# A GNN layer on one core: V turned in another PSUM bank, maxima scanned ahead of sums, the edge residual on VectorE, a halved end, and a new order of the calls

## The chip, the core and the metric

The kernel runs on one core of a Trainium2 chip, in float32 nearly throughout. A core has TensorE (matmul, written PE in the profile, its weight loads PEld), VectorE (DVE), ScalarE (ACT), GpSimd (POOL), and SyncE (SP), which here issues DMAs. The metric is the device time of one execution in microseconds (us); lower is better.

## The reference

There are 100000 nodes with 64 channels and 25000 edges, sorted by destination. The core of what is computed (the rows are normalised and clipped first, h = max(layernorm(x), 0), and the layer's result is added to x):

```
m = h @ weight[0]
x_i, x_j, ea = m[dst] * ew, m[src] * ew, (edge_attr[:, :3] @ W_e + b_e) * ew
e = concat([x_i, x_j, ea]) @ W_pre + b_pre
mean, mn, mx, std = segment mean, min, max and deviation of e over dst
out = concat([m, agg, agg * amp, agg * amp * att]) @ W_post + b_post
gi, gh = out @ W_ih.T + b_ih, h @ W_hh.T + b_hh
r, z = sigmoid(i_r + h_r), sigmoid(i_z + h_z)
n = tanh(i_n + r * h_n)
result = x + (1 - z) * n + z * h
```

A node without edges has constant aggregates, so every row first gets a dense result, and the rows that end a run of edges are written over it.

## The kernel before

The work goes in 25 blocks. A block has 4096 rows (128 partitions x 32 groups, four chunks of 512 columns after two rows are turned side by side) and 1024 edges (eight tiles of 128, two halves). The last block has two chunks and four tiles. Step i handles three blocks at once: the rows and the messages of block i, the aggregates and gates of the edges of p = i - 1 (post, edge gates, mix), and the statistics and scalings of n = i + 1. Every engine has its own `step(i)`, a list of calls written out by hand, and runs it in order; counting semaphores join them. So the order of the calls in the four lists is the schedule.

Rows of one chunk c: ScalarE scales eight groups (scale_rows, XN), TensorE turns them into PSUM bank TIN (rows_in), ScalarE takes them to HT (take_h), TensorE makes four gates in GATE (gates), ScalarE makes SR (gate_r) and z (gate_z), VectorE makes T, U (reset_n L647, input_n L656), ScalarE NN (gate_n), VectorE ZH and ZN (keep_old L665, take_new L672), TensorE turns their sum back into TOUT (rows_out), VectorE adds X into OUT (add_x L683), and SP stores OUT when all chunks are there.

Edges: GpSimd gathers two rows per edge (gather L440, 16 calls per block, one block in the step before it is used), VectorE takes statistics (edge_stats L585), centres (L594), weights them to V (weighted L631). TensorE turns V by tiles into EP (turn_v), ScalarE takes it to VTS (take_v), TensorE makes messages in EP (messages L1392), ScalarE copies them and squares them to H. VectorE scans sums S (L699) and maxima MX (L702, read from EP and held minimum and maximum together), multiplies the sums to MST (means L711), subtracts the squares of ScalarE (variances L716, L721), ScalarE takes roots with two table loads around them. TensorE's post (L1401, L1402) reads MST and MX into EP; VectorE scales and sums it to HO (L726, L730); turn_ho, take_ho and edge_gates (L1424) follow, then RZ, TG and UG (L735, L740), NG, and the mix DG (L745 to L756). GpSimd adds the gathered x to it (finish L450, RES) and scatters the rows (L455, 8 calls per block), when SP has seen the dense store of the block land (blocks_final). SP also saves RES of each block (park).

The PSUM banks TIN, TOUT, GATE (four) and EP (two) take up all eight. EP serves in turn V, messages, post, HO and the edge gates.

## Time and profile before

| what | us |
|---|---|
| time, median of 3 runs | 935.93 (935.56 to 935.96) |
| the profiled execution | 935.87, span 934.0 |
| VectorE (DVE) busy | 840.4, 90% of the span |
| TensorE (PE) busy | 805.1, 86% |
| ScalarE (ACT) busy | 779.0, 83% |
| GpSimd (POOL) busy | 659.9, 71% |

Read first the busy time of a repeated stretch, then each engine's instructions in order of time. A row of the order of time has the start, the duration, the engine, the line, the operation with what it writes and reads, and in brackets how long the engine sat idle before it and who ended that. An operation that is ready may start a little before its predecessor ends, so what an operation costs its engine is the distance from its start to the next start.

### The profile page before, as it was taken

What the parts mean: (1) busy time and instruction counts of PE and PEld (TensorE: products, weight loads), DVE (VectorE), ACT (ScalarE), POOL (GpSimd) and SP (SyncE); (2) the same over time, 40 slices, a digit from 0 to 9 for tenths busy, and PEclk for the clock granted to TensorE, in tenths of its full rate; (3) what the DMA queues carried; (4) which work ended last, traced back from release to release, by engine and by line L of the source; (5) the groups of instructions that cost most, each with busy time, mean ns of one, the idle gap of its engine ahead of it and who ended that gap; (6) DMA issues with size and microseconds to landing.
All of it is one profiled execution on the core that took longest, in us unless ns stands there. A gap on an engine that the chain in (4) does not pass through costs nothing. (4 is left out here: it accounts for less than half of the span.)

```text
span 934.0 us, 13455 instructions
## 1 busy us (share of the span) xinstructions
PE 805.1 (86%) x3753; PEld 503.3 (54%) x3801; DVE 840.4 (90%) x1694; ACT 779.0 (83%) x1618; POOL 659.9 (71%) x641
## 2 busy tenths in 40 slices
PE   3838889999999999999999999999999999999970
PEld 2424565565565565565565565565565565565650
DVE  6887999999999999999999999999999999999860
ACT  3886888988988988988988988988988988989850
POOL 7787477777777777777777777777777777762144
PEclk9969999999999999999999999999999999999995
DMA  4723254254254254254354354254254354352210
GB/s 156 193 83 120 77 188 127 90 186 127 93 188 129 92 189 128 94 190 128 97 188 129 96 188 128 100 185 129 99 186 128 100 186 128 100 183 89 101 74 25
DMA packets 46220, 121.77 MB, mean 130 GB/s; under 512 B 14790, under 2 KB 17932, under 8 KB 40130
## 3 DMA queue, kind: packets, MB, share of 16 engines
q1 hardware_dynamic: 26894, 102.01, 31.8%
q0 software_dynamic: 18816, 18.07, 8.1%
q10 hardware_dynamic: 436, 0.83, 0.2%
q8 instruction: 31, 0.51, 0.2%
q14 instruction: 43, 0.35, 0.1%
HBM read 82.24 MB, written 39.86 MB: 131 GB/s over the span
## 5 line engine op out<-in xcount | busy, mean ns | idle before, releaser
L440 POOL DMA_INDIRECT XG<-in_x,GIDX x392 | 405.7, 1035 | 120.2 <-issue 112.7
L1361 PE MATMUL GATE<-HT,DW 128*128 128x512 f32 x784 | 368.5, 608 | 17.9 <-ACT HT L1061 16.1
L1061 ACT ACTIVATE XN<-X,SHIFT,RSTD 128x64 f32<-128x64 f32 x784 | 270.2, 434 | 4.7 <-DVE SHIFT L618 4.1
L455 POOL DMA_INDIRECT out<-RES,FIRST_SIDX x196 | 211.3, 1078 | 73.0 <-issue 58.3
L1361 PEld LDWEIGHTS GATE<-HT,DW 128*128 128x128 f32 x784 | 138.7, 192 | 174.6 <-issue 97.3
L1061 ACT ACTIVATE NN<-U,DB 128x512 f32<-128x512 f32 x98 | 71.1, 726 | 66.8 <-DVE U L656 66.6
L1424 PE MATMUL EP<-SW,HOT 128*128 128x256 f32 x384 | 98.5, 379 | 1.2
L606 DVE BATCH_NORM_STATS2 STATS<-X 128x6 f32<-128x128 f32 x392 | 85.9, 285 | 6.4 <-DMA X<-in_x 6.4
L1370 PE MATMUL TOUT<-ID,ZH 128*128 128x128 f32 x392 | 60.6, 277 | 29.3 <-DVE OUT L683 29.3
L647 DVE SCALAR_TENSOR_TENSOR T<-GATE,DB,SR 128x512 f32<-128x512 f32 x98 | 73.1, 746 | 12.7 <-ACT SR L1061 11.4
L1370 PEld LDWEIGHTS TOUT<-ID,ZH 128*128 128x128 f32 x392 | 45.3, 141 | 71.5 <-issue 66.7
L1424 PEld LDWEIGHTS EP<-SW,HOT 128*128 128x128 f32 x384 | 73.2, 191 | 13.4 <-issue 0.3
L450 POOL TENSOR_TENSOR RES<-DG,XG 128x512 f32<-128x512 f32 (+1 forms) x25 | 31.1, 1246 | 69.6 <-DVE DG L756 69.6
L1061 ACT ACT_TABLE_LOAD x57 | 73.1, 1283 | 4.0 <-issue 3.1
L656 DVE TENSOR_TENSOR U<-T,GATE 128x512 f32<-128x512 f32 x98 | 67.2, 685 | 9.0 <-DVE T L647 1.0
L1401 PE MATMUL EP<-ROWP,MST 128*128 128x128 f32 x384 | 74.8, 276 | 0.0
L1402 PE MATMUL EP<-ROWP,MX 128*128 128x128 f32 x384 | 74.2, 275 | 0.0
L1061 ACT ACTIVATE GATE<-GATE,DB 128x512 f32<-128x512 f32 x98 | 63.6, 649 | 6.0 <-PE GATE L1361 5.4
L672 DVE SCALAR_TENSOR_TENSOR ZN<-GATE,NN 128x512 f32<-128x512 f32 x98 | 67.0, 684 | 1.4 <-ACT NN L1061 1.4
L699 DVE TENSOR_TENSOR_SCAN S<-SEG,S,H 128x512 f32<-128x512 f32 x48 | 61.1, 1272 | 7.5 <-ACT H L1061 7.3
L1061 ACT ACTIVATE SR<-GATE,DB 128x512 f32<-128x512 f32 x98 | 66.8, 681 | 1.2 <-PE GATE L1361 0.9
L665 DVE TENSOR_TENSOR ZH<-HT,GATE 128x512 f32<-128x512 f32 x98 | 66.5, 678 | 0.3 <-ACT GATE L1061 0.3
(193 smaller groups left out, 1350.9 us busy)
## 6 DMA issues: line engine op xcount, KB each, us to landing
SEG<-seg_rows SPq DMA_DIRECT2D x25, 1536.0 KB
out<-OUT SPq DMA_DIRECT2D x24, 1024.0 KB, 5.0
X<-in_x SPq DMA_DIRECT2D x23, 1024.0 KB
parked<-RES SPq DMA_DIRECT2D x25, 256.0 KB
XG<-in_x,GIDX POOLq DMA_INDIRECT x392
out<-RES,FIRST_SIDX POOLq DMA_INDIRECT x196
ATT<-attr_rows SPq DMA_DIRECT2D x75, 30.0 KB
X<-in_x SPq DMA_DIRECT2D x3, 512.0 KB, 8.1
```

Of the source, the lines that this page charges most:

```text
L440: pool.indirect_dma_start(XG[b.slot][:, t, w, :], None, x, bass.IndirectOffsetOnAxis(GIDX[:, at:at + 1], 0)).then_inc(gathered[b.slot], 16)
L455: pool.indirect_dma_start(out, bass.IndirectOffsetOnAxis(index[:, at + t:at + t + 1], 0), results[:, t, :], None, bounds_check=bound, oob_ ...
L606: last = dve.bn_stats(STATS[:, k, :, :].rearrange("p w k -> p (w k)"), X[b.par][:, 2 * k:2 * k + 2, :].rearrange("p g c -> p c g"))
L647: making("t", stt(T[:, :], GATE[:, 2, :], DB[:, 2:3], SR[c % 2][:, :], ALU.add, ALU.mult))
L656: tt(U[c % 2][:, :], T[:, :], GATE[:, 3, :], ALU.add).then_inc(q["t_u"], 1)
L672: stt(ZN[c % 2][:, :], GATE[:, 1, :], 1.0, NN[c % 2][:, :], ALU.subtract, ALU.mult, reverse0=True)\
L1061: return act.activation(out_, in_, func, **kw)
L1361: mm(GATE[:, g, :], DW[:, g, :], HT[c % 2][:, :], start=True, stop=True).then_inc(q["gates_done"], 1)
L1370: last = mm(TOUT[:, P * k:P * k + P], part[c % 2][:, P * k:P * k + P], ID[:, :], is_transpose=True, start=part is ZH and k == 0, stop=part ...
L1401: mm(to[:, t, :], sums_of(b)[:, cols], OW1[:, 0:P], start=True, stop=False)
L1402: last = mm(to[:, t, :], MX[b.par][:, cols], OW2[:, 0:P], start=False, stop=True)
L1424: last = mm(to[:, t, :], HOT[:, cols], SW[:, :], start=False, stop=t % 2 == 1, skip_group_check=True)
```

## The change

V is turned into bank TIN, half by half, and no longer into EP; every turning into TIN now waits for all copies out of it. `scan` is split into `scan_max` and `scan_sum`; the means wait for the sums, post for the maxima and the copy of the messages. The residual add moves from GpSimd (`finish`) to VectorE (`edge_residual`). In the last step the mix of block 23 is made in halves, each with its own residual, and the scatters of the last two blocks go by halves. The lists of calls of VectorE, ScalarE and TensorE are reordered, in the repeated step and in the first blocks; GpSimd's loses `finish`.

```diff
             def load_segments(b):
...
+                wait(sp, q["scan_done"], b.times(2))
                 wait(sp, q["means_ready"], b.times(1))
...
             def scatter(b, final=False, tiles=TILES):
-                pool.wait_ge(q["res_done"], b.times(1, 1))
...
+                    for h in range(tiles // TH):
+                        pool.wait_ge(q["res_halves"], 2 * (b.off - BLOCKS + 2) + h + 1)
+                        rows_to_out(FIRST_SIDX, TILES * b.off + TH * h, RES[b.par][:, TH * h:TH * h + TH, :], scattered[b.par], TH)
...
-                if ends:
-                    finish(i.next(-2))
...
             def means(i):
-                dve.wait_ge(q["scan_done"], i.times(2, halves_of(i)))
+                dve.wait_ge(q["sums_scanned"], i.times(2, halves_of(i)))
...
+            def edge_residual(b, tiles=TILES):
+                t = slice(0, tiles)
+                if b.j is not None or b.off > 1:
+                    dve.wait_ge(scattered[b.par], b.next(-2).pair(16 * TILES))
+                    dve.wait_ge(q["parked_rows"], b.times(16, -16))
+                after("dg")
+                tt(RES[b.par][:, t, :], DG[:, t, :], XG[b.slot][:, t, 0, :], ALU.add).then_inc(q["res_done"], 1)
...
+            def turned_copied():
+                if rows_turned[0]:
+                    pe.wait_ge(q["td_copied"], rows_turned[0])
+                if halves_turned[0]:
+                    pe.wait_ge(q["vt_copied"], halves_turned[0])
...
-            def turn_v(i):
+            def turn_v(i, h):
+                if h >= halves_of(i):
+                    return
                 pe.wait_ge(q["norm_done"], i.times(1, 1))
-                wait(pe, q["gru_u"], i.next(-2).times(2, 2))
-                tiles_turned(V, q["vt_done"], tiles_of(i))
+                turned_copied()
+                halves_turned[0] += 1
+                for t in range(TH):
+                    last = tr(TIN[:, P * t:P * t + P], V[:, TH * h + t, :], ID[:, :])
+                last.then_inc(q["vt_done"], 1)
...
             def messages(i, h, of=EP):
...
-                pe.wait_ge(q["vt_copied"], i.times(2, halves_of(i)))
+                wait(pe, q["gru_u"], i.next(-2).times(2, 2))
+                pe.wait_ge(q["vt_copied"], i.times(2, h + 1))
...
             def post(b, scans, tiles=TILES, to=EPT):
...
+                    pe.wait_ge(q["qk_evac"], scans.times(2, halves_of(scans)))
                     pe.wait_ge(q["scan_done"], scans.times(2, halves_of(scans)))
```

The new order of the repeated step, one list per engine (p = i - 1, n = i + 1):

- VectorE: edge_stats(n), add_x(p, 3), reset_n(i, 0), keep_old(i, 0), keep_h(i), input_n(i, 0), scan_sum(i, 0), scan_max(i, 0), take_new(i, 0), scan_max(i, 1), scan_sum(i, 1), reset_n(i, 1), keep_old(i, 1), row_stats(n, 0), input_n(i, 1), means(i), take_new(i, 1), post_scaled(p), variances(i), post_sum(p), variances_up(i), row_stats(n, 1 to 3), reset_n(i, 2), keep_old(i, 2), input_n(i, 2), rstd(n), add_x(i, 0), shifts(n), edge_reset_n(p, 0), weights(n), edge_input_n(p, 0), reset_n(i, 3), centre_edges(n), take_new(i, 2), weighted(n), edge_reset_n(p, 1), add_x(i, 1), input_n(i, 3), edge_input_n(p, 1), keep_old(i, 3), add_x(i, 2), edge_mix_less(p), take_new(i, 3), edge_mix_times(p), edge_mix_plus(p), edge_residual(p).
- ScalarE: messages(i, 0), take_h(i, 1), messages(i, 1), gate_n(i, 0), scale_rows(i, 2), gate_r(i, 1), gate_z(i, 1), scale_rows(i, 3), take_h(i, 2), gate_n(i, 1), squares_of_means(i), gate_r(i, 2), gate_z(i, 2), take_h(i, 3), take_ho(p), roots(i), edge_gates_rz(p, 0), gate_r(i, 3), gate_n(i, 2), scale_rows(n, 0), edge_gates_rz(p, 1), edge_gate_n(p, 0), gate_z(i, 3), take_h(n, 0), gate_n(i, 3), edge_gate_n(p, 1), scale_rows(n, 1), gate_z(n, 0), take_v(n, 0), gate_r(n, 0), take_v(n, 1).
- TensorE: messages(i, 0), rows_in(i, 1), messages(i, 1), gates(i, 1), rows_in(i, 2), post(p, i), gates(i, 2), rows_in(i, 3), turn_ho(p), rows_out(i, 0), edge_gates(p, 0), gates(i, 3, (0, 2)), rows_out(i, 1), edge_gates(p, 1), gates(i, 3, (3, 1)), rows_in(n, 0), rows_out(i, 2), gates(n, 0, (0, 2)), turn_v(n, 0), gates(n, 0, (3, 1)), rows_out(i, 3), turn_v(n, 1).

In the first block add_x(b0, 2) comes ahead of the scans, both maxima ahead of both sums, and the amplitudes behind weighted(b1). In the last step VectorE's tail is:

```diff
                 add_x(i, 0)
+                mix_half(p, 0)
                 edge_reset_n(p, 1)
                 edge_input_n(p, 1)
                 post_scaled(i, LAST_TILES, LAST_POST)
                 post_sum(i, LAST_TILES, LAST_POST)
                 add_x(i, 1)
-                edge_mix_less(p)
-                edge_mix_times(p)
-                edge_mix_plus(p)
+                mix_half(p, 1)
                 edge_reset_n(i, 0, LAST_GATES)
                 edge_input_n(i, 0, LAST_GATES)
-                edge_mix_less(i, LAST_TILES)
-                edge_mix_times(i, LAST_TILES)
-                edge_mix_plus(i, LAST_TILES)
+                mix_half(i, 0)
```

## Rows read from the trace of the kernel before

**Rows 1.** Busy time of each engine in one repeated step, clock, DMA share.
```profile
400.00:435.00 35.00, 32.29 (x153) 20.20 (x154) 33.32 (x67) 31.13 (x67) 26.53 (x26) 1.00 0.43 138
```

**Rows 2.** VectorE in order of time: first operation of step 2 and of step 24.
```profile
113.64 0.74 DVE L647 SCALAR_TENSOR_TENSOR T<-GATE,DB,SR 128x512 f32<-128x512 f32 x1
...
882.71 0.75 DVE L647 SCALAR_TENSOR_TENSOR T<-GATE,DB,SR 128x512 f32<-128x512 f32 x1
```

**Rows 3.** GpSimd in order of time: a middle step and the end.
```profile
463.16 1.26 POOL L450 TENSOR_TENSOR RES<-DG,XG 128x512 f32<-128x512 f32 x1 [1.20 <-DVE DG L756]
...
889.64 1.01 POOL L455 DMA_INDIRECT out<-RES,FIRST_SIDX  x1 [6.09 <-SPq L372]
...
907.06 1.26 POOL L450 TENSOR_TENSOR RES<-DG,XG 128x512 f32<-128x512 f32 x1 [7.42 <-DVE DG L756]
...
923.41 0.97 POOL L455 DMA_INDIRECT out<-RES,FIRST_SIDX  x1 [0.30 <-issue]
```

**Rows 4.** VectorE in order of time, second half of a middle step.
```profile
455.85 0.42 DVE L735 TENSOR_TENSOR TG<-EP,RZ 128x256 f32<-128x256 f32 x1
...
457.24 1.22 DVE L631 SCALAR_TENSOR_TENSOR V<-EC,RW 128x1024 f32<-128x1024 f32 x1
458.38 0.74 DVE L647 SCALAR_TENSOR_TENSOR T<-GATE,DB,SR 128x512 f32<-128x512 f32 x1
...
462.99 0.68 DVE L683 TENSOR_TENSOR OUT<-X,TOUT 128x512 f32<-128x512 f32 x1
```

**Rows 5.** VectorE in order of time, around the variances of the same step.
```profile
444.20 0.67 DVE L730 TENSOR_TENSOR HO<-T,EP 128x512 f32<-128x512 f32 x1
...
447.88 1.22 DVE L716 TENSOR_TENSOR MST<-MST,M 64x1024 f32<-64x1024 f32 x1 [0.42 <-ACT M L1061]
449.13 0.69 DVE L656 TENSOR_TENSOR U<-T,GATE 128x512 f32<-128x512 f32 x1
```

**Rows 6.** ScalarE in order of time, the same step.
```profile
433.92 2.76 ACT L1061 ACTIVATE XN<-X,SHIFT,RSTD 128x64 f32<-128x64 f32 x8
...
446.79 1.06 ACT L1061 ACTIVATE M<-MST 64x1024 f32<-64x1024 f32 x1
...
450.59 1.28 ACT L1061 ACT_TABLE_LOAD   x1
...
464.80 0.66 ACT L1061 ACTIVATE GATE<-GATE,DB 128x512 f32<-128x512 f32 x1
465.37 0.74 ACT L1061 ACTIVATE NN<-U,DB 128x512 f32<-128x512 f32 x1
465.99 1.20 ACT L1061 ACTIVATE H<-EP 64x512 f32<-64x512 f32 x2
467.21 0.60 ACT L1061 ACTIVATE HT<-TIN 128x512 f32<-128x512 f32 x1
```

**Rows 7.** TensorE in order of time, the same step.
```profile
440.59 0.39 PE L1402 MATMUL EP<-ROWP,MX 128*128 128x128 f32 x2
...
455.02 1.88 PE L1361 MATMUL GATE<-HT,DW 128*128 128x512 f32 x4
...
464.71 1.02 PE L1392 MATMUL EP<-VTS,QW 128*128 128x512 f32 x2
```

**Rows 8.** GpSimd in order of time: the last gather of block 2.
```profile
77.36 0.95 POOL L440 DMA_INDIRECT XG<-in_x,GIDX  x1 [0.30 <-issue]
```

**Rows 9.** VectorE in order of time: first row statistics of block 2.
```profile
90.00 0.88 DVE L606 BATCH_NORM_STATS2 STATS<-X 128x6 f32<-128x128 f32 x4 [1.26 <-DMA X<-in_x]
```

**Rows 10.** SP's queue in order of time: store, loads of X.
```profile
75.81 0.37 SPq L377 DMA_DIRECT2D out<-OUT  x1
...
82.64 0.43 SPq L352 DMA_DIRECT2D X<-in_x  x1
...
431.16 0.43 SPq L352 DMA_DIRECT2D X<-in_x  x1
```

**Rows 11.** Busy time in a quarter of a us; second last is the DMA share.
```profile
439.25:439.50 0.25, 0.25 (x5) 0.25 (x4) 0.25 (x3) 0.00 (x0) 0.09 (x1) 1.00 0.48 172
```

More of the change, by code:

```diff
@@ L696, in scan @@
                 before = EB - 1 if h == 0 else HALF - 1
[L697 removed]
                 m0 = -BIG if first else MX[i.par if h else 1 - i.par][:, before:before + 1]
[L699 to L700 removed]
+                dve.wait_ge(q["qk_evac"], i.times(2, h + 1))
                 wait(dve, q["scan_done"], i.times(2, h))
@@ L703, in scan, with scan_sum @@
                     .then_inc(q["scan_done"], 1)
+            def scan_sum(i, h):
+                if h >= halves_of(i):
+                    return
+                cols = slice(HALF * h, HALF * h + HALF)
+                first = h == 0 and i.j is None and i.off == 0
+                before = EB - 1 if h == 0 else HALF - 1
+                s0 = 0.0 if first else S[:, before:before + 1]
+                dve.wait_ge(q["seg_loaded"], i.times(16, 16))
+                dve.wait_ge(q["qk_evac"], i.times(2, h + 1))
+                wait(dve, q["sums_scanned"], i.times(2, h))
+                dve.tensor_tensor_scan(S[:, cols], KEEP_B[:, cols], H[:, cols], s0, ALU.mult, ALU.add)\
+                    .then_inc(q["sums_scanned"], 1)
             def means(i):
-                dve.wait_ge(q["scan_done"], i.times(2, halves_of(i)))
+                dve.wait_ge(q["sums_scanned"], i.times(2, halves_of(i)))
                 if chunks_of(i) == CHUNKS:
@@ L780, in step @@
                     post_scaled(p)
+                variances(i)
+                if old:
+                    post_sum(p)
+                variances_up(i)
                 if new:
                     row_stats(n, 1)
-                if old:
-                    post_sum(p)
-                means(i)
-                if new:
-                    row_stats(n, 2)
-                reset_n(i, 2)
-                variances(i)
-                input_n(i, 2)
-                variances_up(i)
+                    row_stats(n, 2)
+                    row_stats(n, 3)
+                reset_n(i, 2)
+                keep_old(i, 2)
+                input_n(i, 2)
+                if new:
+                    rstd(n)
+                add_x(i, 0)
+                if new:
+                    shifts(n)
                 if old:
                     edge_reset_n(p, 0)
-                keep_old(i, 2)
-                if old:
-                    edge_input_n(p, 0)
-                if new:
-                    row_stats(n, 3)
-                add_x(i, 0)
-                if new:
-                    centre_edges(n)
-                    rstd(n)
-                    shifts(n)
-                take_new(i, 2)
                 if new:
@@ L807, in step @@
                 if old:
-                    edge_reset_n(p, 1)
-                    edge_input_n(p, 1)
-                add_x(i, 1)
+                    edge_input_n(p, 0)
+                reset_n(i, 3)
+                if new:
+                    centre_edges(n)
+                take_new(i, 2)
                 if new:
                     weighted(n)
-                reset_n(i, 3)
+                if old:
+                    edge_reset_n(p, 1)
+                add_x(i, 1)
                 input_n(i, 3)
+                if old:
+                    edge_input_n(p, 1)
                 keep_old(i, 3)
+                add_x(i, 2)
                 if old:
                     edge_mix_less(p)
-                    edge_mix_times(p)
                 take_new(i, 3)
                 if old:
+                    edge_mix_times(p)
                     edge_mix_plus(p)
-                add_x(i, 2)
+                    edge_residual(p)
             def zeros():
@@ L1020, in _, with mix_half @@
                 step(At(None, k))
+            def mix_half(b, h):
+                tiles = slice(TH * h, TH * h + TH)
+                dve.wait_ge(q["tanh_g"], b.times(2, h + 1))
+                dve.wait_ge(q["res_done"], BLOCKS - 2)
+                making("dg", tt(DG[:, tiles, :], HO[b.par][:, tiles, 0:C], NG[:, tiles, :], ALU.subtract))
+                after("dg")
+                making("dg", tt(DG[:, tiles, :], DG[:, tiles, :], RZ[:, tiles, C:P], ALU.mult))
+                after("dg")
+                making("dg", tt(DG[:, tiles, :], DG[:, tiles, :], NG[:, tiles, :], ALU.add))
+                dve.wait_ge(scattered[b.par], b.next(-2).pair(16 * TILES))
+                dve.wait_ge(q["parked_rows"], b.times(16, -16))
+                after("dg")
+                tt(RES[b.par][:, tiles, :], DG[:, tiles, :], XG[b.slot][:, tiles, 0, :], ALU.add).then_inc(q["res_halves"], 1)
             def last_step(i, p):
@@ L1029, in last_step @@
                 post_sum(p)
-                scan(i, 0, TOUT)
+                scan_max(i, 0, TOUT)
+                scan_sum(i, 0)
                 means(i)
@@ L1162, in messages @@
                 act.wait_ge(q["qk_done"], i.times(2, h + 1))
-                wait(act, q["scan_done"], i.next(-1).times(2, h + 1))
+                wait(act, q["sums_scanned"], i.next(-1).times(2, h + 1))
                 cols = slice(HALF * h, HALF * h + HALF)
@@ L1268, in _ @@
             squares_of_means(b0)
+            take_h(b1, 0)
             scale_rows(b1, 1)
```

147 lines of the change are left out of this document (81 added, 66 removed).

## Prediction, made before the changed kernel was run

> **What bounds the kernel now.** I read the busy time of one repeated step first, then VectorE's order of time, then ScalarE's, TensorE's, GpSimd's and the queue's. A middle step takes 35.00 us, and in it VectorE is busy 33.3, TensorE 32.3, ScalarE 31.1 and GpSimd 26.5 at the full granted clock [rows 1]. No engine is far below the others, so what matters is less the work than who waits for whom. From the first operation of step 2 (113.64) to that of the last step (882.71) [rows 2] lie 22 steps in 769.07 us, 34.96 each. Ahead of them are 113.64 us of tables and first blocks, behind them 51.3 us of end. These three parts are the sum: 113.6 + 769.1 + 51.3 = 934.0, the span; the profiled run took 935.87, 1.87 more, and it lies at the median of 935.93.
>
> **Part 1, the residual add.** It leaves GpSimd, where RES takes 1.26 us and 0.27 to the next issue, after 1.20 idle [rows 3]. GpSimd's own pass over 16 gathers and 8 scatters is then 35.00 - 1.20 - 1.26 - 0.27 = 32.3 us. On VectorE the add is one more operation of 512 columns. These take 0.68, and a successor that does not depend starts 0.08 before the end (1.22 long, 1.14 to the next, [rows 4]), so 0.60. VectorE's load becomes 33.3 + 0.6 = 33.9 us per step. That is the floor of every order of calls.
>
> **Part 2, the order.** I lay the new order out with spacings of the old trace and look for the closed ring of waits. All spacings are start to start. It begins at `means(i)`, which must not overwrite MST before `post(p, i)` has read it.
>
> Leg A, means to `edge_reset_n(p, 0)`. Means 1.14, take_new 0.60, post_scaled 0.71, then the variances at +2.45. The 0.71 is 0.60 and a hold: after the 64-partition subtract the next operation starts 1.25 later [rows 5], where operations of 1024 columns otherwise give way after 1.14 [rows 4]. The squares on ScalarE, 1.06 long [rows 6], start at 1.26 and end at 2.32, so VectorE is just the later one. The new order has four such changes per step, the old three. Variances 1.25: post_sum at 3.70. From post_sum's start over TensorE's turning and ScalarE's two copies to the next free ScalarE slot are 2.59 us (444.20 in [rows 5] to 446.79 in [rows 6]): 6.29. The roots with their two table loads, then the sigmoid of the first gates to TG, took 450.59 [rows 6] to 455.85 [rows 4] = 5.26, of which one sigmoid of 0.59 now comes later: 4.67. Leg A is **10.96**.
>
> Leg B, edge_reset_n(p, 0) to `add_x(i, 1)`. The two short operations 0.79 (they and one of 0.60 make 1.39, [rows 4]), reset_n 0.66 (0.74 long, less 0.08, [rows 4]), centre 1.14, take_new 0.60, weighted 1.14, edge_reset 0.34: **4.67**. ScalarE's second sigmoid would release the last of them at almost the same moment, 0.02 later or earlier.
>
> Leg C, add_x(i, 1) to the sigmoid gate_z(n, 0). The add frees TOUT and TensorE turns 8 parts: 1.72 from the add (462.99, [rows 4]) to the next matmul (464.71, [rows 7]). Then two gates of n, 4 x 0.43 = 1.72; the first half of V, 0.44; two more gates with their latency 1.88 [rows 7]; 0.06 to ScalarE: **5.82**. The second of them needs take_new(i, 3), which is earlier.
>
> Leg D, gate_z(n, 0) to means. Sigmoid 0.57; copy of V's first half 0.59 and 0.05 to TensorE, since the second half now goes into the same bank; its four transposes 0.49; TensorE's message to ScalarE 1.28 (464.71 in [rows 7] to 465.99 in [rows 6]); messages 1.22, copy 0.50, messages 1.22, tanh 0.62 [rows 6]; then scaling of rows, turning and all of post: 433.92 [rows 6] to 440.59 + 0.39 [rows 7] = 7.06, and 0.04. In all 0.57 + 0.64 + 0.49 + 1.28 + 1.22 + 0.50 + 1.22 + 0.62 + 7.10 = 13.64, with every handover rounded up by a hundredth or less; I take **13.60**.
>
> Ring: 10.96 + 4.67 + 5.82 + 13.60 = **35.05 us** for a step. VectorE then waits some 0.8 us at means and 0.4 at the first edge_reset_n. The old waits (for the squares, for SR, after T) go, and these two are what is late next: the added residual costs nothing by itself, and costs up to 0.60 a step if that slack were gone. 22 x 35.05 = 771.1, against 769.1: **+2.0 us**. Scanning the maxima first is already in it: post waits for both maxima only, and those end at 8.9 us of the step, before the row turning ahead of it.
>
> A page speaks against this. The Trainium skill, "VectorE: DVE Perf Modes", section "The DRAIN you can't avoid", says that the next operation does not start until the pipe is empty; [rows 4] has a start 0.08 before the end, so the measurement decides. The same page, section "Two Vector instructions with no wait between them", says an operation is held until all before it have finished when its first input or its output starts in another quadrant than the last; the 1.25 of [rows 5] agrees. By the first rule the added residual would take 0.68 of VectorE instead of 0.60, by the second the four changes of the new order cost 0.11 each against three now: either moves VectorE's floor by 0.1 us a step and leaves the ring.
>
> **Part 3, the first steps.** edge_stats(n) moves to the head of step(i). In step(b1) it wants the last gather of block 2, issued at 77.36 and 0.95 long [rows 8]. The landing is not in a row; I take 1.1 after that (bounds 0 and 3), so 79.4. Queued behind it on VectorE is `add_x(b0, 3)`, for which SP waits before it stores block 0 and loads X of block 2. 1.6 for the statistics and 0.68 give a store at 81.7, against 75.81. X's issue (82.64) is 6.83 us behind that store [rows 10], through the small cell of the late flags, and the end of VectorE's wait (90.00, [rows 9]) 7.36 more. So `row_stats(b2, 0)` starts at 95.9. From there 1.40 to means, 10.96 + 4.67 to add_x(i, 1), 5.98 for the ten operations after (six of 0.60, one of 0.34, the two dependent ones 0.72 each, the residual 0.60), and 0.9 for the flags: step 2 starts at 119.8, not 113.64: **+6.2 us**. The moved amplitudes save some us ahead of step 1, but they end in the same wait for gathers, so I put them at nothing; without that cover they would give 1 to 3.
>
> **Part 4, the end.** In the last step the whole queue of scatters is serial on GpSimd. Now scatters of block 22 begin 6.93 us after the step's start (889.64), block 23 has its RES at 24.35 (907.06) and the last issue is at 923.41 + 0.97 [rows 3], 41.7 after. In the new order the first sigmoid is late by 1.6, add_x(p, 3) comes at 3.0 instead of 1.5, and the scatters start at 8.5. The four rows of the first half of block 23 are ready near 18.5 (mix_half(p, 0) lies in VectorE's wait for RZ), so 20 scatters follow each other at 1.28: last start 32.8, 0.97 long, and 0.5 for waits between parts: 34.3. The stretch behind the last scatter, 9.6 us, I keep. 43.9 against 51.3: **-7.4 us**, with bounds of -5 (halves ready late) and -9.
>
> **What hides.** The gathers of a block are issued in the step before: 32.3 + 1.1 = 33.4 after res_done, and the step is 35.05, so 1.6 spare. X of the next block: issued at 431.16 [rows 10], and the DMA engines were still half busy at 439.4 [rows 11], so 8.4 after issue. In the new step it is issued at 2.7 and asked for at 11.2: it lands at 11.1. A later landing is first eaten by the 0.8 of the means. SP's new wait for scan_done is met before means_ready. The extra waits on qk_evac hold no one, since the maximum scan behind them waits for it too. The residual waits for scatters and the park of two blocks back, both half a step old.
>
> **The sum.** 119.8 + 771.1 + 43.9 = 934.8, and 1.87: **936.7 us**, 0.8 above the profiled 935.87. A tenth of a us in the ring is 2.2 us. About 0.2% is what a measurement of this kernel can tell from no change.
>
> **The rivals.** (a) The ring is looser than laid out: one edge of it is not binding, as leg D's copies or the roots begin earlier, and a step takes 34.6. For it: 25 handovers, each rounded up a little, and VectorE's floor of 33.9 leaves room. Against: every spacing is from a row. 119.8 + 761.2 + 43.9 + 1.87 = 926.8. (b) No ring at all, VectorE bound at 34.0 with GpSimd close: 119.8 + 748 + 43.9 + 1.87 = 913.6. Against: the chain means, squares, turning, roots. (c) **Slower**: ScalarE's leg takes over. edge_reset_n(p, 1) waits for a sigmoid behind scale_rows(n, 0), and the two are within 0.02. The eight scalings took 2.76 where I used 2.66; if ScalarE starts that stretch 0.3 later, the step is 35.35 and the time 943.3. It decides as soon as the sigmoid ends later than 15.3 us after means. (d) X lands over 9.9 us after its issue; 11 us would cost 1.1 a step, 961. (e) The halved end does not help since stores still gate the scatters: the forecast plus 5, 941.7.
>
> **How the numbers follow.** Forecast 0.42 (own range 932 to 941), (a) 0.28, (b) 0.07, (c) 0.14, (d) 0.04, (e) 0.05. Range 922 to 945 leaves out (b) and (d) and some tails. Faster is (a), (b) and the low edge of the forecast, 0.38. The same is the middle of the forecast, 0.28; slower 0.34.
>
> **What would show it.** Step to step spacing of any VectorE line in the middle: 35.05, or 34.6, or 34.0. The wait of the means' line for TensorE's EP (0.8 us a step) and before TG on ScalarE's RZ (0.4). One wait of edge_stats on XG till 79.4, one of X till 95.9. At the end scatters without a gap. The forecast is wrong if means does not wait for post, or if step 1 does not wait for gathers.

## The result, and the profile after

The changed kernel takes **942.37 us** (942.07 to 942.6, 4 runs) where the kernel before took 935.94 beside it (935.56 to 936.8, 4 runs): a ratio of 1.0062, with an interval of 1.0047 to 1.0077. It is slower by 6.4 us. The forecast was 936.7, which is no change, with faster (0.38) a little likelier than slower (0.34). The time lies in the wide range of 922 to 945 and just outside the forecast's own 932 to 941, and it went the less likely way. The profiled execution took 942.4 with a span of 940.6, against 934.0 before.

The profile page of the changed kernel, the span and the busy time of each engine:

```profile
span 940.6 us, 13589 instructions
...
PE 822.3 (87%) x3801; PEld 510.2 (54%) x3801; DVE 848.1 (90%) x1723; ACT 788.0 (84%) x1618; POOL 644.4 (69%) x616
```

The busy time of one repeated step, the columns as in [rows 1]:

```profile
400.00:435.00 35.00, 32.68 (x155) 20.23 (x154) 33.46 (x68) 31.32 (x66) 25.88 (x25) 1.00 0.44 138
```

In a 35 us stretch VectorE carries 33.46 instead of 33.32, since its part of the step has grown but so has the step; GpSimd has lost 0.65. The clock is the full one in both. Nothing in these two rows says why the kernel is slower. The waits do. VectorE's waits in the changed kernel: releaser, us in total, times, longest.

```profile
DVE MST L716 <- PE EP L1461: 15.6, 21, 0.9
DVE TG L740 <- ACT RZ L1092: 14.6, 26, 2.0
DVE STATS L601 <- DMA X<-in_x: 11.8, 5, 5.2
DVE STATS L580 <- DMA XG<-in_x,GIDX: 10.7, 3, 8.2
```

L716 is `means`, L740 `edge_reset_n`, L601 `row_stats`, L580 `edge_stats`. The first two are the two waits that the forecast named. The fourth is new: edge_stats had none before. VectorE in order of time: the statistics of step 1, the first operation of step 2, the corners of the ring in a middle step, the two late steps, and the residual ahead of the last step:

```profile
80.50 1.66 DVE L580 BATCH_NORM_STATS2 STATS<-XG 128x6 f32<-128x128 f32 x8 [8.24 <-DMA XG<-in_x,GIDX]
...
96.99 0.88 DVE L601 BATCH_NORM_STATS2 STATS<-X 128x6 f32<-128x128 f32 x4 [5.25 <-DMA X<-in_x]
...
121.20 1.66 DVE L580 BATCH_NORM_STATS2 STATS<-XG 128x6 f32<-128x128 f32 x8
...
415.86 1.22 DVE L716 TENSOR_TENSOR MST<-S,SEG 128x1024 f32<-128x1024 f32 x1 [0.83 <-PE EP L1461]
...
418.31 1.23 DVE L721 TENSOR_TENSOR MST<-MST,M 64x1024 f32<-64x1024 f32 x1
419.57 0.69 DVE L735 TENSOR_TENSOR HO<-T,EP 128x512 f32<-128x512 f32 x1
...
426.85 0.42 DVE L740 TENSOR_TENSOR TG<-EP,RZ 128x256 f32<-128x256 f32 x1 [0.42 <-ACT RZ L1092]
...
431.50 0.68 DVE L678 TENSOR_TENSOR OUT<-X,TOUT 128x512 f32<-128x512 f32 x1
...
451.05 1.23 DVE L716 TENSOR_TENSOR MST<-S,SEG 128x1024 f32<-128x1024 f32 x1 [0.84 <-PE EP L1461]
...
544.25 1.67 DVE L580 BATCH_NORM_STATS2 STATS<-XG 128x6 f32<-128x128 f32 x8 [1.00 <-DMA XG<-in_x,GIDX]
...
791.59 1.67 DVE L580 BATCH_NORM_STATS2 STATS<-XG 128x6 f32<-128x128 f32 x8 [1.41 <-DMA XG<-in_x,GIDX]
...
896.03 0.69 DVE L768 TENSOR_TENSOR RES<-DG,XG 128x512 f32<-128x512 f32 x1
```

Step 2 begins at 121.20, not 113.64 [rows 2]: **+7.6 us**. The last step can begin when the residual gives way, 0.6 after 896.03, so at 896.6; 22 steps in 775.4 against 769.1 is **+6.4**. From there to 940.6 are 44.0 against 51.3: **-7.3**. The sum, +6.7, is the 6.6 by which the spans differ. The end on GpSimd, first and last scatter of edge rows [rows 3]:

```profile
904.56 1.99 POOL L449 DMA_INDIRECT out<-RES,FIRST_SIDX  x1 [26.26 <-SPq L376]
...
930.35 0.98 POOL L449 DMA_INDIRECT out<-RES,FIRST_SIDX  x1 [0.31 <-issue]
```

| | forecast | measured |
|---|---|---|
| first steps | +6.2 | +7.6 |
| 22 middle steps | +2.0 | +6.4 |
| the end | -7.4 | -7.3 |
| sum | +0.8 | +6.7 |

From means to means is 451.05 - 415.86 = **35.19 us** in a regular step, where 35.05 was forecast. 22 x 0.14 is 3.1 of the 4.4 us by which the middle was missed. The other 1.3 lie around the two steps in which edge_stats waits for gathers, 1.00 and 1.41 us; the step behind each is 0.5 shorter (edge_stats to edge_stats 34.67 and 34.69), so that about half of the wait comes back.

### The profile page after: what moved, and what is told of

Read it like the earlier page. It is cut to its first block and busy times, and to the rows that moved or that the text cites. A ratio compares the mean times of both kernels' runs of the same rounds, so it can differ in the third digit from the quotient of the medians.

```text
span 940.6 us, 13589 instructions
## 1 busy us (share of the span) xinstructions
PE 822.3 (87%) x3801; PEld 510.2 (54%) x3801; DVE 848.1 (90%) x1723; ACT 788.0 (84%) x1618; POOL 644.4 (69%) x616
## 5 line engine op out<-in xcount | busy, mean ns | idle before, releaser
L444 POOL DMA_INDIRECT XG<-in_x,GIDX x392 | 417.5, 1065 | 179.9 <-issue 112.6
L1411 PE MATMUL GATE<-HT,DW 128*128 128x512 f32 x784 | 385.7, 616 | 33.9 <-ACT HT L1092 16.2
L449 POOL DMA_INDIRECT out<-RES,FIRST_SIDX x196 | 216.0, 1102 | 105.3 <-issue 59.2
L601 DVE BATCH_NORM_STATS2 STATS<-X 128x6 f32<-128x128 f32 x392 | 81.7, 282 | 12.5 <-DMA X<-in_x 11.8
L1400 PEld LDWEIGHTS TIN<-ID,XN 128*128 128x128 f32 x392 | 48.2, 143 | 65.2 <-issue 36.5
L1400 PE MATMUL TIN<-ID,XN 128*128 128x128 f32 x392 | 61.4, 280 | 10.2 <-ACT XN L1092 10.2
L1092 ACT ACTIVATE H<-EP 64x512 f32<-64x512 f32 x96 | 56.5, 588 | 14.0 <-PE EP L1449 11.0
```

Of the source, the lines that this page charges most:

```text
L444: pool.indirect_dma_start(XG[b.slot][:, t, w, :], None, x, bass.IndirectOffsetOnAxis(GIDX[:, at:at + 1], 0)).then_inc(gathered[b.slot], 16)
L449: pool.indirect_dma_start(out, bass.IndirectOffsetOnAxis(index[:, at + t:at + t + 1], 0), results[:, t, :], None, bounds_check=bound, oob_ ...
L601: last = dve.bn_stats(STATS[:, k, :, :].rearrange("p w k -> p (w k)"), X[b.par][:, 2 * k:2 * k + 2, :].rearrange("p g c -> p c g"))
L1092: return act.activation(out_, in_, func, **kw)
L1400: last = tr(TIN[:, P * k:P * k + P], XN[i.par][:, g:g + 2, :].rearrange("p g c -> p (g c)"), ID[:, :])
L1411: mm(GATE[:, g, :], DW[:, g, :], HT[c % 2][:, :], start=True, stop=True).then_inc(q["gates_done"], 1)
```

## The experiments

The questions were: is the ring of waits what sets the step, or is VectorE's sum of work (the theory of the ring says that work may be added in one place for nothing and in another at full price); what do the single parts of the change cost; and what do the two losses, first steps and ring, give back when they are mended. Every run has its own runs of the kernel before beside it, at 935.95 to 936.25.

**1. The same 0.60 us in two places.** An idle operation of 512 columns is added to each middle step, ahead of the means, or between edge_input_n(p, 0) and reset_n(i, 3).

The diff shows both places; delay_slack has the first, delay_ring the second.

```diff
+            def extra(b):
+                after("dg")
+                tt(DG[:, :, :], XG[b.slot][:, :, 0, :], XG[b.slot][:, :, 1, :], ALU.add)
...
                 input_n(i, 1)
+                if new and old and i.off > 1:
+                    extra(i)
                 means(i)
...
                     edge_input_n(p, 0)
+                if new and old and i.off > 1:
+                    extra(i)
                 reset_n(i, 3)
```

> The changed kernel with one idle operation of 512 columns more on VectorE in each of the 22 middle steps (0.60 us in the stream: it writes DG, which nobody reads before it is written again), put just ahead of the means, where VectorE waits 0.83 us for TensorE's post. Theory (the ring means, edge_reset_n(p, 0), add_x(i, 1), gate_z(n, 0), means sets the step): the operation is swallowed by that wait, which falls to about 0.23 us, the step stays at 35.2 us and the time at 942.4, within 1.5. Rival (VectorE's sum of work sets the step): 22 x 0.60 = 13.2 us more, 955.5.

> The same idle operation, 0.60 us, in the same 22 steps, but between edge_input_n(p, 0) and reset_n(i, 3), that is inside leg B of the ring (edge_reset_n(p, 0) to add_x(i, 1)), where VectorE waits for nobody. Theory of the ring: leg B becomes 5.25 instead of 4.65, the step 35.8, 22 x 0.60 = 13.2 us more, 955.5 (953 to 957), and the wait of the means grows from 0.83 us by less than that or stays. Rival (the ring runs through ScalarE and TensorE alone and add_x(i, 1) has room): no change, 942.4. VectorE's sum as the bound gives 955.5 here too; the run beside this one tells those two apart.

In the slack: 942.62 us (940.06 to 943.28), ratio 1.0054 (1.0034 to 1.0074), that is +0.25 us for 22 operations. In the ring: **952.68** (952.21 to 953.24), ratio 1.0176 (1.0155 to 1.0197). VectorE in order of time, the means with the operation ahead of them:

```profile
238.10 1.23 DVE L716 TENSOR_TENSOR MST<-S,SEG 128x1024 f32<-128x1024 f32 x1 [0.23 <-PE EP L1467]
...
273.29 1.22 DVE L716 TENSOR_TENSOR MST<-S,SEG 128x1024 f32<-128x1024 f32 x1 [0.23 <-PE EP L1467]
```

and with it inside leg B:

```profile
419.53 1.23 DVE L716 TENSOR_TENSOR MST<-S,SEG 128x1024 f32<-128x1024 f32 x1 [0.83 <-PE EP L1467]
...
455.32 1.23 DVE L716 TENSOR_TENSOR MST<-S,SEG 128x1024 f32<-128x1024 f32 x1 [0.84 <-PE EP L1467]
```

In the first the wait fell from 0.83 to 0.23 us, by the 0.60 put there, and the step stayed at 35.19. In the second the wait stayed at 0.83 and the step became 35.79. VectorE's sum of work is not what bounds the kernel: it is the same in both. The second run is 10.3 us slower than the changed kernel and not 13.2; its 21 steps from step 2 to step 23 take 751.25 us where the changed kernel's take 740.26, 11.0 more for 12.6, mostly because no late gather is left in it. Its last gather ends 3.0 us ahead of edge_stats, where it ends 1.8 ahead in the changed kernel: the step is 0.6 longer, and GpSimd's pass over its 24 calls happens to be 0.6 shorter (32.4 us, 406.40 to 438.84). Step 2 also begins 1.0 us earlier, at 120.17.

**2. The residual add.** It is left out for all blocks but the last two (the edges' result is then the mix without x), or moved from GpSimd to VectorE in the old order, with nothing else of the change.

```diff
# no_residual_add, to the changed kernel
-                making("dg", tt(DG[:, t, :], DG[:, t, :], NG[:, t, :], ALU.add))
...
-                tt(RES[b.par][:, t, :], DG[:, t, :], XG[b.slot][:, t, 0, :], ALU.add).then_inc(q["res_done"], 1)
+                tt(RES[b.par][:, t, :], DG[:, t, :], NG[:, t, :], ALU.add).then_inc(q["res_done"], 1)
# residual_alone, to the kernel before
-                if ends:
-                    finish(i.next(-2))
...
                     edge_mix_plus(p)
+                    edge_residual(p)
                 add_x(i, 2)
```

> The changed kernel without the residual add of blocks 0 to 22: edge_mix_plus writes RES itself, so the gathered x is not added to those edge rows. VectorE has one operation of 0.68 us less in each step, behind the ring's last VectorE operation and ahead of its wait for post. Theory (ring): a step stays at 35.19, VectorE's wait at means grows from 0.83 to 1.5; the time falls only by what the two late gathers and step 1 cost, to 941 us (939.5 to 942.5). Rival (VectorE's own work bounds the step): 0.72 us a step, 16 us in all, 926.

> The kernel before with one part of the change alone: the residual add of the edges on VectorE behind edge_mix_plus(p), none on GpSimd. If the old order too is a ring with slack at VectorE's head, the 0.60 us is eaten by its waits (1.7 us idle a step) and the time stays at 936 to 938; if the add lies on the path, it is up to 22 x 0.60 = 13.2 us more, 949. I expect most of the slack to be in front of the means and behind the squares, and the add to lie ahead of add_x(i, 2), so 940 (936 to 946).

Left out: 940.06 us (937.96 to 941.37), ratio 1.0041 (1.003 to 1.0052). The step stays at 35.19 (413.18 to 448.37 at the means). The means wait 0.92 us and not the 1.5 that was expected: the second reset_n now waits too, 0.32, and takes its share of the slack. In the profiled run step 2 begins 3.2 us earlier, at 117.97, so most of what the time gives back lies in the first steps. In the old order: **953.77** (952.23 to 955.37), ratio 1.019 (1.0163 to 1.0216), 17.7 us for one add, more than the 13.2 at which I had put the worst case. VectorE in order of time in that kernel:

```profile
433.46 0.69 DVE L746 TENSOR_TENSOR DG<-DG,RZ 128x512 f32<-128x512 f32 x1
434.07 0.69 DVE L668 SCALAR_TENSOR_TENSOR ZN<-GATE,NN 128x512 f32<-128x512 f32 x1
434.67 0.68 DVE L751 TENSOR_TENSOR DG<-DG,NG 128x512 f32<-128x512 f32 x1
435.48 0.69 DVE L759 TENSOR_TENSOR RES<-DG,XG 128x512 f32<-128x512 f32 x1
436.09 0.68 DVE L679 TENSOR_TENSOR OUT<-X,TOUT 128x512 f32<-128x512 f32 x1
```

The residual starts 0.81 after the sum that it reads and gives way after 0.61. An operation that needs nothing from its neighbour starts 0.60 behind it (434.07 to 434.67). So the add costs 0.61 and the 0.21 by which it stands back, 0.82 a step: the 21 steps take 752.68 us where they take 735.35, 0.83 each. No wait of the old order shrinks to make room for it. From 400 to 610 us VectorE waits for the squares, for SR and for H 2.5, 2.2 and 1.6 us in the kernel before and 2.6, 2.3 and 1.6 here.

What the 0.21 is made of shows in the changed kernel. The residuals of blocks 0 and 1 have no waits for scatters and park ahead of them (the `if` in `edge_residual`), those from block 2 on have. VectorE in order of time, blocks 1 and 2:

```profile
154.43 0.69 DVE L760 TENSOR_TENSOR DG<-DG,NG 128x512 f32<-128x512 f32 x1
155.16 0.69 DVE L768 TENSOR_TENSOR RES<-DG,XG 128x512 f32<-128x512 f32 x1
...
189.66 0.69 DVE L760 TENSOR_TENSOR DG<-DG,NG 128x512 f32<-128x512 f32 x1
190.48 0.69 DVE L768 TENSOR_TENSOR RES<-DG,XG 128x512 f32<-128x512 f32 x1
```

The spacing is 0.73 without the two waits and 0.82 with them, in every block after. Where the add is left out, the sum writes RES and carries the same two waits, and its spacing goes from 0.71 in the first two blocks to 0.81. So about 0.12 is the dependence on the operation ahead, which any such pair has (435.42 to 436.14 is 0.72), and 0.10 the two waits, though both had long been met.

In the new order the same pair stands 0.83 apart (436.14 and 436.97), and taking the add away leaves the step at 35.19, since the means behind it wait anyway. That is what the new order buys: it carries an operation that the old order could not.

**3. The halved end alone**, in the kernel before: mix_half for the last two blocks, each half with its residual on VectorE, and scatters by halves.

```diff
                 add_x(i, 0)
+                mix_half(p, 0)
                 edge_reset_n(p, 1)
...
-                edge_mix_less(p)
-                edge_mix_times(p)
-                edge_mix_plus(p)
+                mix_half(p, 1)
                 edge_reset_n(i, 0, LAST_GATES)
                 edge_input_n(i, 0, LAST_GATES)
-                edge_mix_less(i, LAST_TILES)
-                edge_mix_times(i, LAST_TILES)
-                edge_mix_plus(i, LAST_TILES)
+                mix_half(i, 0)
```

> The kernel before, with the halved end alone: residuals of blocks 23 and 24 on VectorE in halves, scatters of the last two blocks by halves. Theory (the serial scatters of the end wait for RES of block 23, 24.4 us into the last step, and now start on its first half): the last scatter ends 34.3 us after the last step's start instead of 41.7, and the time is 928.5 us (927.5 to 930.5). Rival (the stores of the dense blocks or the last block's gates hold the scatters): 931 to 935.

**929.76 us** (929.09 to 930.72), ratio 0.9933 (0.9916 to 0.9951). This part is worth 6.2 us by itself, and all of it lies in the end. GpSimd's first and last scatter of the end there:

```profile
889.01 1.01 POOL L458 DMA_INDIRECT out<-RES,FIRST_SIDX  x1 [5.58 <-SPq L375]
...
916.86 0.97 POOL L458 DMA_INDIRECT out<-RES,FIRST_SIDX  x1 [0.30 <-issue]
```

The last scatter is issued 6.5 us earlier than in [rows 3]. If these two parts simply add, the old order with the residual and the halved end would stand at 953.8 - 6.2 = 947.6; the changed kernel is at 942.4. By this estimate the new order and V's bank together bring 5 us, after the loss of the first steps. No run has the order or V's bank without the rest, so how the 5 us fall to the two is not shown.

**4. The order of the scans.** The second sum goes ahead of the second maximum again.

```diff
-                scan_max(i, 1)
                 scan_sum(i, 1)
+                scan_max(i, 1)
                 reset_n(i, 1)
```

> The changed kernel with one call put back: in step(i) the second sum is scanned ahead of the second maximum again, as in the old order (scan_sum(i, 1), then scan_max(i, 1)). The second maximum then ends 1.18 us later in VectorE's stream, 12.4 after the 402.4 of its step's start becomes 10.0 after instead of 8.8; TensorE's post, which waits for it and starts at 9.6 after today, starts some 0.5 us later, and so does means. Theory (post closes the ring): 0.4 to 0.6 us a step, 23 steps, 952 to 956, and the wait of means grows from 0.83 to about 1.3 us. Rival (the order of the scans is hidden by the wait of means and by the row turning ahead of post): 942.4, no change.

**953.0 us** (951.49 to 953.37), ratio 1.0171 (1.0155 to 1.0188). TensorE's first post matmul, then VectorE's means:

```profile
417.06 0.46 PE L1460 MATMUL EP<-ROWP,MST 128*128 128x128 f32 x2 [0.38 <-DVE MX L693]
```

```profile
420.98 1.22 DVE L716 TENSOR_TENSOR MST<-S,SEG 128x1024 f32<-128x1024 f32 x1 [1.45 <-PE EP L1461]
```

Post is now released by the maxima, the means wait 1.45 us, and a step takes 35.80, 0.61 more. Scanning the maxima first is an essential part: without it leg D ends 0.6 us later.

**5. The first repair: statistics of block 2 later in step 1.** In this step alone edge_stats(n) goes from the head to behind reset_n(i, 1).

```diff
                 p, n = i.next(-1), i.next()
-                if new:
+                early = i.off > 1
+                if new and early:
                     edge_stats(n)
...
                 reset_n(i, 1)
+                if new and not early:
+                    edge_stats(n)
                 keep_old(i, 1)
```

> The changed kernel, with VectorE's edge_stats(n) of step 1 alone moved from the head of the list to behind reset_n(i, 1); all other steps as changed. Theory (the first steps lose 7.6 us since VectorE waits 8.2 us for the last gather of block 2, and the store of block 0 and the load of X queue behind that wait): SP stores block 0 near 74 instead of 82.8, X of block 2 is there near 88 instead of 97.0, step 2 starts near 113.5 instead of 121.2, and the time is 934.9 us (933 to 937). Rival (the first steps are bound by ScalarE's and TensorE's chain anyway, as they were before): step 2 starts near 119 and the time is 940 or more.

**932.0 us** (930.86 to 932.39), ratio 0.9951 (0.9933 to 0.997): 10.4 less than the changed kernel, and 1 us under the expected 933 to 937. SP's queue of that kernel:

```profile
72.77 0.37 SPq L381 DMA_DIRECT2D out<-OUT  x1
...
78.68 0.43 SPq L353 DMA_DIRECT2D X<-in_x  x1
```

and of the changed one:

```profile
82.77 0.37 SPq L381 DMA_DIRECT2D out<-OUT  x1
...
88.43 0.43 SPq L353 DMA_DIRECT2D X<-in_x  x1
```

Store and load are 10 us earlier, edge_stats takes its rows at 85.58 without a wait, and step 2 begins at 111.38, 9.8 us earlier than in the changed kernel and 2.3 earlier than in the kernel before. So the chain gathers, edge_stats, add_x(b0, 3), store, X is the whole loss of the first steps and more. The middle steps are as they were, 35.19, and in none of them is a gather late.

**6. The second repair: V behind the gates.** TensorE turns V's first half behind all four gates of n, not between them.

```diff
                     gates(n, 0, (0, 2))
-                    turn_v(n, 0)
                     gates(n, 0, (3, 1))
+                    turn_v(n, 0)
```

> The changed kernel, with one call of TensorE's list moved: turn_v(n, 0) stands behind gates(n, 0, (3, 1)) instead of between the two pairs of gates. Theory (a step is the closed ring means, squares, turning, roots, edge_reset_n, add_x(i, 1), rows_out(i, 2), gates of n, gate_z(n, 0), copies of V, messages, scaling, post, means): the ring loses the 0.44 us of the turning, a step takes 34.75 instead of 35.19, held up to some 34.85 by GpSimd's gathers that end closer to VectorE's statistics; the time is 934.5 us (932 to 937). Rival (VectorE's own work bounds the step): no change, 942.4. VectorE's wait at means falls from 0.83 to about 0.4.

**929.82 us** (929.38 to 933.53), ratio 0.9943 (0.9923 to 0.9964), under the expected 932 to 937; the step of 34.75 and the wait of 0.4 came as expected. VectorE's means there:

```profile
410.72 1.23 DVE L716 TENSOR_TENSOR MST<-S,SEG 128x1024 f32<-128x1024 f32 x1 [0.40 <-PE EP L1461]
...
445.48 1.23 DVE L716 TENSOR_TENSOR MST<-S,SEG 128x1024 f32<-128x1024 f32 x1 [0.40 <-PE EP L1461]
```

A step takes 34.76 us, 0.43 less, which is the 0.44 of four transposes that leg C carried; the means' wait shrinks by the same 0.43, from 0.83. In the changed kernel ScalarE's sigmoid waits for the last gate, and V's turning, which stands ahead of that gate, is not yet wanted by anyone. It stood in the ring. 22 x 0.43 is 9.5 us; the rest of the 12.5 is step 2, which begins 1.7 us earlier (119.52), and the late gathers, of which one of 0.23 us is left.

**7. Both repairs.**

> The changed kernel with both repairs: the statistics of block 2 taken later in step 1 (first steps 9.8 us shorter by its own run), and V's first half turned behind all four gates of n instead of between them (a step of 34.76 instead of 35.2 us). If the two are independent: 929.8 - 9.8 = 920.0 (918.5 to 922). Rival: with step 2 starting earlier and steps of 34.76, GpSimd (33.1 us for its pass, then up to 1.8 for the landing) is late in some steps, which gives back 1 to 5 us: 921 to 925.

**923.63 us** (921.72 to 925.95), ratio 0.9857 (0.9833 to 0.988): 18.7 us less than the changed kernel and 12.5 less than the one before, the fastest of all runs here. It is 4.2 above what the two give when added (10.4 and 12.5 off 942.4 are 919.5), as the rival had it. Five steps are longer than 34.8, and in four of them the edge statistics or the row statistics are seen to wait; two of these waits in VectorE's order of time:

```profile
646.84 0.88 DVE L601 BATCH_NORM_STATS2 STATS<-X 128x6 f32<-128x128 f32 x4 [1.33 <-DMA X<-in_x]
...
775.20 1.67 DVE L580 BATCH_NORM_STATS2 STATS<-XG 128x6 f32<-128x128 f32 x8 [0.92 <-DMA XG<-in_x,GIDX]
```

The profiled run is the slowest of the four (925.95). In it step 2 begins at 112.09, where the two gains added would give 109.7, so that 2.4 us do not add in the first steps. In the 21 steps behind it some 2.6 are such waits, and the late gathers of the changed kernel, some 1.5 us, had been counted as a gain in both single runs.

**8. Three attempts beyond it**, of which none held. edge_stats(n) behind reset_n(i, 1) in all middle steps:

```diff
-                if new:
-                    edge_stats(n)
                 if old:
                     add_x(p, 3)
...
                 reset_n(i, 1)
+                if new:
+                    edge_stats(n)
                 keep_old(i, 1)
```

> The kernel with both repairs (923.6 us), and edge_stats(n) behind reset_n(i, 1) in all middle steps, not in step 1 alone. It should end the late gathers (each then has over 10 us of cover) and 1.7 us earlier store and load X. The two kinds of late transfers cost 2.6 us in the 21 middle steps of the run with both repairs. Beyond that: in its steps take_new(i, 0) stands 1.6 us behind the statistics and holds TensorE's gates(i, 1) by 0.65 us, and with them the row turning and the post; that goes too. Theory: 0.4 us a step off means' wait, and 2.6: 923.6 - 8.8 - 2.6 = 912 (910 to 917). Rival (TensorE's messages and ScalarE's scalings ahead of post hold it anyway): only the 2.6, 921.

934.32 us (931.04 to 934.93), ratio 0.9967 (0.9954 to 0.998), 10.7 **above** both_repairs: theory and rival both fall. VectorE in order of time:

```profile
429.40 0.69 DVE L678 TENSOR_TENSOR OUT<-X,TOUT 128x512 f32<-128x512 f32 x1 [0.52 <-PE TOUT L1420]
...
438.20 0.75 DVE L642 SCALAR_TENSOR_TENSOR T<-GATE,DB,SR 128x512 f32<-128x512 f32 x1 [0.31 <-issue]
438.87 1.66 DVE L580 BATCH_NORM_STATS2 STATS<-XG 128x6 f32<-128x128 f32 x8
...
442.40 1.23 DVE L716 TENSOR_TENSOR MST<-S,SEG 128x1024 f32<-128x1024 f32 x1
```

The late gathers are gone and so is the means' wait for post, but the step is 35.33. At the step's head the 1.6 us of statistics had covered add_x(p, 3)'s wait for TensorE, which now shows (0.52). And reset_n(i, 1) now stands idle for 0.31; the row calls it issue, but ScalarE's sigmoid of that chunk ends at 438.17, 0.03 ahead of it. From there to the means VectorE has no gap (438.20 to 442.40), and the statistics are 1.6 us of it: they lie on the ring now, where they had lain ahead of the release. This is read from the rows; no further run tests it.

With add_x(i, 1) ahead of take_new(i, 2), weighted(n) and edge_reset_n(p, 1) as well, and then the same in the kernel with both repairs alone:

```diff
+                add_x(i, 1)
                 take_new(i, 2)
                 if new:
                     weighted(n)
                 if old:
                     edge_reset_n(p, 1)
-                add_x(i, 1)
```

> As both_and_stats_late, and add_x(i, 1) ahead of take_new(i, 2), weighted(n) and edge_reset_n(p, 1) in the middle steps: 2.1 us earlier in VectorE's stream. If leg C of the ring (add_x(i, 1) frees TOUT, TensorE turns, gates of n, sigmoid) binds, the step loses up to what TensorE then has to wait for UG and its own queue instead, 0.2 to 0.3 us: 5 to 6 us less than both_and_stats_late. Rival: the operations moved behind it (the second RZ product, V, the third take_new) now come 0.6 us later and hold TensorE's second edge gates and V's turning: no gain, or up to 0.6 us a step more, 12 us.

> The kernel with both repairs (923.6 us, 34.76 a step, edge_stats at the step's head) and add_x(i, 1) ahead of take_new(i, 2), weighted(n) and edge_reset_n(p, 1) in the middle steps. In the run with both repairs TensorE's third row turning out starts at 420.15, the end of add_x(i, 1) at 420.01, where its own queue would let it start at 419.93. If the ring still runs through add_x(i, 1): 0.2 us a step less, 34.55 and 919 (917.5 to 921). Rival: the operations moved behind it come 0.6 us later, and take_new(i, 2), which releases TensorE's gate of the fourth chunk, holds it: no gain or up to 0.4 us a step more, 924 to 932.

934.37 (934.09 to 935.07), ratio 0.998 (0.997 to 0.999), no gain over its neighbour; and 928.18 (927.52 to 928.92), ratio 0.9919 (0.9905 to 0.9932), 4.5 above both_repairs. From means to means its shortest step is 34.79, no less than the 34.76 of both_repairs. So add_x(i, 1) is no longer what closes the ring at 34.76, or something of equal length stands beside it. Most steps take 34.95 to 35.05. In these edge_stats starts 0.8 to 0.9 us after the residual, where 0.61 is the spacing without a wait; in ten of them the wait is long enough to be listed, 4.0 us in all. A step in which it is not:

```profile
637.26 0.69 DVE L768 TENSOR_TENSOR RES<-DG,XG 128x512 f32<-128x512 f32 x1
638.08 1.67 DVE L580 BATCH_NORM_STATS2 STATS<-XG 128x6 f32<-128x128 f32 x8
```

GpSimd's pass from 638.23 to 671.59 is 33.4 us there, against 32.6 with the second repair alone (398.04 to 430.68), and its last gather ends 0.6 us ahead of the residual's start instead of 1.15. So GpSimd's pass and the landing now hold nearly every step by about 0.2 us, and over 21 steps that accounts for most of the 4.5 us. Why the same calls take GpSimd longer there is open.

## Why the prediction was right or wrong

**What bounds the kernel: right.** The closed ring means, edge_reset_n(p, 0), add_x(i, 1), gate_z(n, 0), means sets the step; experiment 1 shows it, experiment 4 shows leg D in it (0.61 later there, 0.61 a step more), and experiment 6 shows leg C's term for V to a hundredth.

**Part 1, the residual: half right.** In the new order it costs nothing, as said (experiment 2). Its price on the path was sized at 0.60; it is 0.82. Part 1 left out that the add reads what the operation ahead of it has just written (0.12), though part 3 had 0.72 for dependent ones, and the two waits ahead of it (0.10); the reading of GpSimd's gain (nothing on the path) stood.

**Part 2, the order: right in its legs, short in one.** Leg A 415.86 to 426.85 is 10.99 for 10.96, leg B 4.65 for 4.67. ScalarE in order of time gives the other two:

```profile
402.12 0.66 ACT L1092 ACTIVATE GATE<-GATE,DB 128x512 f32<-128x512 f32 x1 [0.70 <-PE GATE L1411]
...
405.18 1.19 ACT L1092 ACTIVATE H<-EP 64x512 f32<-64x512 f32 x2 [0.48 <-PE EP L1449]
...
408.73 2.74 ACT L1092 ACTIVATE XN<-X,SHIFT,RSTD 128x64 f32<-128x64 f32 x8
```

Leg C, to 402.12 + 35.19 = 437.31, is 5.81 for 5.82. **Leg D is the step that failed**: 415.86 - 402.12 = 13.74, where the forecast's terms made 13.64 and it took 13.60. From the sigmoid to the first H are 3.06 for 2.98, and from the scalings to the means 7.13 for 7.10; the middle, 3.55 for 3.56, was right. Of the 0.14 that were missing, 0.04 had been trimmed because "every handover" was "rounded up", and 0.10 were terms that were too short, 0.08 of them in the copies of V and the first message. 0.14 x 22 = 3.1 us. The two waits, 0.8 at the means and 0.4 at edge_reset_n, came out at 0.83 and 0.42. The hold after the 64-partition subtract, 1.25 in [rows 5], is 1.26 in the new place (418.31 to 419.57).

The Trainium skill, "VectorE: DVE Perf Modes", section "Two Vector instructions with no wait between them", has such an operation held until all earlier ones are done, and the trace agrees again. (Its condition is wider than the prediction put it: any input that starts in another quadrant, not the first alone.) The prediction took the same page's section "The DRAIN you can't avoid" to speak against a start before the predecessor's end. That section adds that a next operation that is not held starts earlier, and so the trace agrees with it: 434.07 to 434.67 is 0.60 for an operation of 0.69.

**Part 3, the first steps: right in mechanism, 1.4 short.** The gathers of block 2 had landed at 80.5 and not 79.4. The last one was issued at 77.99, 0.63 after that of [rows 8], and landed 2.5 after its issue, not 2.05; the 1.1 from its end to the landing stood in no row, and was 1.6. Another 0.3 came on the way to step 2.

**Part 4, the end: right in mechanism, and to 0.1 by some luck.** It takes 44.0 for 43.9, with the scatters one behind another to 930.35. But they start 7.9 after the step's start and not 8.5, the last starts at 33.7 and not 32.8, as the first of them alone takes 1.99, and behind the last lie 9.3 and not 9.6.

**What hides: wrong.** "1.6 spare" for the gathers was put at no cost. GpSimd's pass is longer than 32.3: in the changed kernel it starts at 402.74 and ends at 435.81, 33.1 us. GpSimd in order of time at the end of a regular step and of a late one:

```profile
434.87 0.94 POOL L444 DMA_INDIRECT XG<-in_x,GIDX  x1 [0.30 <-issue]
437.93 0.94 POOL L444 DMA_INDIRECT XG<-in_x,GIDX  x1 [2.12 <-DVE RES L768]
...
787.40 0.94 POOL L444 DMA_INDIRECT XG<-in_x,GIDX  x1 [0.30 <-issue]
790.45 0.94 POOL L444 DMA_INDIRECT XG<-in_x,GIDX  x1 [2.11 <-DVE RES L768]
```

The pass is the same in both, and GpSimd waits 2.1 us for RES in both. But at 437.58 edge_stats does not have to wait, 1.8 us after the last gather ends, and in the late step it can go on only at 791.59, 3.2 after. The landing varies by more than 1.4 us from step to step, and the new place of edge_stats at the step's head took away its cover: in the kernel before, the last gather ended at 426.96 and edge_stats began at 438.67, 11.7 us later. The cost was a distribution and not a margin: 20 steps nothing, two steps 1.0 and 1.4. In experiment 5, with the same step and the same 1.8 us, no gather of a middle step was late; what makes one late is open.

**The rivals.** Of (a), the looser ring, nothing came, since the spacings held. The slower rival (c) gave 943.3, nearer to the time than the forecast, but that is luck. Its step was 35.35 where 35.19 was measured, and its reason is not there: edge_reset_n(p, 1) waits for no one (426.85 to 431.17 is filled), though ScalarE's sigmoid ends only 0.05 us ahead of it, 15.26 after the means and so just short of the rival's 15.3. With the measured sizes put in, 0.14 in the ring, the late gathers, the first steps and the end, the working gives 936.7 + 3.1 + 1.3 + 1.4 + 0.1 = 942.6, for the 942.4 of the profiled execution.

## What to carry over

Where a ring of waits sets the step, an operation's price is given by its place in the ring, not by the engine's load: 0.60 us cost nothing at the means and 0.60 a step some 12 us further on. Find out what each new operation stands in front of before moving it, and look for one that stands in the ring and is not yet wanted (V's turning, 0.43 us a step and 9.5 in all). Do not trim a sum of measured spacings: 22 steps turn 0.14 us into 3. Put an independent operation between two that depend. When a consumer of a transfer moves to the head of a step, ask which DMA's cover it gives up, in the first steps above all, and what its own length had covered behind it.

## What had not been expected of the hardware

- A VectorE operation of 512 columns that reads what the one directly ahead has written starts 0.71 to 0.73 us after it, where an independent one starts after 0.60; with one operation between them nothing shows (433.46 to 434.67 in experiment 2). Two more semaphore waits ahead of the dependent operation make it 0.81 to 0.83, though they are long met (0.73 at 155.16, 0.82 at 190.48). In the mix three parts stand in such a chain (435.42, 436.14, 436.97: 0.72 and 0.83).
- Between the end of the last gather on GpSimd and the moment at which its reader may go on lie at most 1.8 us in a regular step of the changed kernel and 3.2 in a late one, with the same instructions ahead of it. In the kernel of experiment 1 with steps of 35.79 us the last gather ends 3.0 us ahead, and none is late.
- GpSimd's pass over the same 24 calls is not one number: 32.4 us in experiment 1, 32.6 in experiment 6, 33.1 in the changed kernel, 33.4 in the last kernel of experiment 8, in which single calls take up to 2.0 us where most take 0.94 to 0.98.
- Two repairs that touch different parts were not additive by 4.2 us. Part of it had been counted twice; the rest is waits for gathers and for X, and a first part that gained less.
